# The top MLP of a CIN recommender kernel: layer 1 by batch rows, last norm applied after the product, last layer on VectorE

**Trace summary.** One profiled execution on the slowest core, in us unless ns is written; L12 is line 12 of the kernel. 1 busy time (PEld: TensorE's weight loads), 2 busy tenths in 40 slices (PEclk: granted clock), 3 DMA queues, 4 the chain that ended last, 5 costly groups with the idle time before them and its releaser, 6 DMA issues.

```text
span 293.6 us, 4999 instructions; the slowest of 8 cores (288.2 to 293.6 us)
## 1 busy us (share of the span) xinstructions
PE 277.5 (95%) x1298; PEld 223.3 (76%) x1298; DVE 246.1 (84%) x798; ACT 228.0 (78%) x780; POOL 221.9 (76%) x214
## 2 busy tenths in 40 slices
PE   3729999999999999999999999989999999999996
PEld 3726666588878888888888888868888888888885
DVE  5099694588798798899889988999898899889882
ACT  4204696798798788988988989859988888888831
POOL 5578400069879799998999999859999999999930
PEclk9969999999999999999999999999999999999999
DMA  6700966040000000000000000000000000000000
GB/s 145 192 4 7 306 220 195 10 176 0 2 1 2 0 2 0 1 1 2 0 1 1 2 0 1 2 2 0 1 3 0 0 0 4 0 0 0 4 0 0
DMA packets 4304, 9.48 MB, mean 32 GB/s; under 512 B 1357, under 2 KB 2083, under 8 KB 4276
## 3 DMA queue, kind: packets, MB, share of 16 engines
q1 hardware_dynamic: 3494, 8.98, 10.1%
q0 software_dynamic: 608, 0.16, 0.7%
q10 hardware_dynamic: 174, 0.03, 0.1%
HBM read 9.16 MB, written 0.00 MB: 31 GB/s over the span
## 4 chain that ended last, share of the span: by engine, by line
PE 67%; DVE 4%; issue 0%; ACT 0%
PE bank L836 21%; PE bank L838 21%; PE bank L837 21%; DVE ARENA L671 2%; PE bank L878 1%; PE bank L866 1%; PE bank L809 1%; PE bank L803 1%; PE bank L876 1%; PE bank L903 1%; DVE rb L604 0%; PE bank L897 0%; DVE ARENA L650 0%; DVE ra L602 0%; DVE ARENA L639 0%
## 5 line engine op out<-in xcount | busy, mean ns | idle before, releaser
L301 POOL TENSOR_TENSOR ARENA<-ARENA 128x512 f32<-128x512 f32 x188 | 195.0, 1066 | 22.4 <-ACT ARENA L449 17.6
L449 ACT ACTIVATE ARENA<-bank,emb 128x128 f32<-128x128 f32 x636 | 180.4, 386 | 20.9 <-PE bank L838 17.8
L671 DVE SCALAR_TENSOR_TENSOR ARENA<-bank,emb,ARENA 128x128 f32<-128x128 f32 x518 | 149.6, 344 | 5.6 <-PE bank L838 2.7
L836 PE MATMUL bank<-WH,PH 128*128 128x512 f32 x320 | 125.9, 394 | 0.0
L838 PE MATMUL bank<-WH,PL 128*128 128x512 f32 x320 | 123.5, 386 | 0.0
L837 PE MATMUL bank<-WL,PH 128*128 128x512 f32 x320 | 122.8, 384 | 0.0
L836 PEld LDWEIGHTS bank<-WH,PH 128*128 128x128 f32 x320 | 60.1, 188 | 13.0 <-ACT ARENA L449 0.4
L838 PEld LDWEIGHTS bank<-WH,PL 128*128 128x128 f32 x320 | 60.0, 188 | 12.3
L837 PEld LDWEIGHTS bank<-WL,PH 128*128 128x128 f32 x320 | 60.2, 188 | 11.2 <-issue 0.2
L735 PEld LDWEIGHTS bank<-eye,ARENA 128*112 128x112 f32 (+2 forms) x112 | 16.9, 184 | 20.0 <-issue 19.4
L393 ACT COPY ARENA<-bank 112x512 f32<-112x512 f32 (+2 forms) x28 | 16.2, 587 | 19.4 <-PE bank L735 18.2
(11 more groups left out here) (90 smaller groups left out, 144.3 us busy)
## 6 DMA issues: line engine op xcount, KB each, us to landing
ARENA<-in_w SPq DMA_DIRECT2D x8, 624.0 KB, 5.5
ARENA<-in_near SPq DMA_DIRECT2D x4, 256.0 KB
ARENA<-in_wt SPq DMA_DIRECT2D x1, 768.0 KB
ARENA<-in_wt SPq DMA_DIRECT2D x1, 512.0 KB
ARENA<-in_w0a SPq DMA_DIRECT2D x1, 448.0 KB
ARENA<-in_w0b SPq DMA_DIRECT2D x1, 448.0 KB
ARENA<-in_near SPq DMA_DIRECT2D x1, 320.0 KB
emb<-in_tbl,idx POOLq DMA_INDIRECT x19, 7.0
```

The costliest lines, as they stand in the source:

```text
L301: return nc.gpsimd.tensor_tensor(dst, one, two, ALU.add)
L449: ins = nc.scalar.activation(V[:, v % NV, O * i:O * i + O], U[place(g) % NRING][:, O * i:O * i + O], ACT.Copy, scale=X[:, m, u % D:u % D + 1])
L671: nc.vector.scalar_tensor_tensor(dst, U[place(g) % NRING][:, O * i:O * i + O], X[:, m, u % D:u % D + 1], ZERO[:] if fresh else accD[:, u % ...
L836: nc.tensor.matmul(dst, PH[:, k, d, :], WH[:, k, cols], start=True, stop=False)
```

**Timings so far.**

| | before |
|---|---|
| time, median of 3 (range) | 297.12 us (297.1 to 297.58) |
| the profiled execution, its own time | 295.67 us |
| its span on the slowest core | 293.6 us (cores 288.2 to 293.6) |
| TensorE matmul busy | 277.5 us, 95% |
| VectorE busy | 246.1 us, 84% |
| ScalarE busy | 228.0 us, 78% |
| GpSimd busy | 221.9 us, 76% |

**Task.**

```python
def cin(x, ws, bs):                          # x: batch x 39 fields x 16; three layers, 128 units each
    prev, logit = x, []
    for k in range(3):
        z = einsum('bmd,bhd->bdmh', x, prev).reshape(b, 16, -1)
        t = transpose(einsum('bdc,co->bdo', z, ws[k]) + bs[k], (0, 2, 1))
        t = t / sqrt(sum(t * t, axis=(-2, -1), keepdims=True))
        logit.append(t); prev = t
    return sum(concatenate(logit, axis=1), axis=-1)        # batch x 384

h = concatenate([cin(e, ...), dense_ctx], axis=1)          # batch x 400
h = maximum(h @ W_top1 + b_top1, 0)                        # 400 -> 512
h = maximum(h @ W_top2 + b_top2, 0)                        # 512 -> 256
y = h @ W_top3                                             # 256 -> 1
```

**Modification.** Layer 1 is computed batch on partitions, 512 features wide: H0B = context and bias + SN0 W + SN1 W, copied by ScalarE to H0; UB = (unscaled third sum) W; VectorE makes HS = UB * inv + H0 in four pieces. Each piece is transposed by TensorE and goes through ReLU on ScalarE (H1). Layer 2 is one 256-wide accumulation with its bias as a one-row product; layer 3 is one VectorE operation with accum_out, and Y is a column, stored from 128 partitions. GpSimd adds up all banks of the last step itself. Part of the third sum moves into step NU-2. The transposes of the first two sums come one step later.

```diff
-        BT2 = sb("BT2", [128, F2 // 128])
-        WT3 = sb("WT3", [128, F2 // 128])
+        WT3 = part(top_at + 2688 + F1, F2)
+        BT2 = part(top_at + 2688 + F1 + F2, F2 + BC)[0:1, :]
+        H0, HS = V[:, 0, :], V[:, 1, :]
+        H2, Y = V[:, 2, 0:F2], V[:, 2, F2:F2 + 1]
-        HB, S2B, H2B, YB = [PS[7], PS[3], *rest[0:2]], rest[2], rest[3:5], rest[5]
+        H0B, UB, S2B, H2B, HB = PS[7], PS[3], rest[4], rest[5], [*rest[0:3], PS[7]]
 # sync
-                             (BT2[:], a["bt2"]), (WT3[:], a["wt3"])):
+                             (BT2, a["bt2"]), (WT3, a["wt3"].to_broadcast([BC, F2]))):
             sp.wait_ge(y_ready, 1)
-            sp.dma_start(out, Y).then_inc(y_out, 16)
+            sp.dma_start(out.rearrange("o b -> b o"), Y).then_inc(y_out, 16)
 # gpsimd
-            for u in range(1, NU):
+            for u in range(1, NU - 1):
...
+            both(NU - 2)
+            first_pair(NU - 1)
+            fold(NU - 2)
+            finish(NU - 2)
+            second_pair(NU - 1)
+            both(NU - 1)
 # scalar: scale_s0, keep_sum, diagonal at u == D+4, D+5, D+6 (were D+3, D+4, D+5); at the end
             take_root(2)
-            keep_sum(4, 2, S2B[:, 0:BC])
-            for f in range(0, F1 // 128, 2):
+            act.wait_ge(h0_made, 1)
+            nc.scalar.copy(H0, H0B[:]).then_inc(h0_kept, 1)
+            for f in range(F1 // 128):
                 act.wait_ge(h1_made, f + 1)
-                nc.scalar.activation(H1[:, f, :], HB[f][:, 0:BC], ACT.Relu).then_inc(h1_scalar, 1)
-            act.wait_ge(h2_made, 1)
-            nc.scalar.activation(H2[:, 0, :], H2B[0][:, 0:BC], ACT.Relu, bias=BT2[:, 0:1]).then_inc(h2_scalar, 1)
-            act.wait_ge(y_made, 1)
-            nc.scalar.copy(Y, YB[0:1, 0:BC]).then_inc(y_ready, 1)
+                nc.scalar.activation(H1[:, f, :], HB[f][:, 0:BC], ACT.Relu).then_inc(h1_ready, 1)
 # vector
+                    if b == 2 and u == NU - 2:
+                        dve.wait_ge(squared, NU - SUMD)
+                        sum_parts(2, D // SUMD - 1, TT[:, (NU - SUMD - 1) % NTS, :]).then_inc(chain, 1)
...
+            nc.vector.reduce_sum(SR, TT[:, first:first + SUMD, :].rearrange("b s o -> b o s"),
+                                 axis=AX.X).then_inc(sum_ready, 1)
             dve.wait_ge(last_summed, 1)
             nc.vector.scalar_tensor_tensor(TT[:, (NU - 1) % NTS, :], LASTB[:, 0:O], inv[:, 1:2], BIAS[:, 1, :],
                                            ALU.mult, ALU.add).then_inc(t_ready, 1)
-            part_sum(NU - 2)
             sum_squares(2)
-            sum_parts(2, SR).then_inc(chain, 1)
+            dve.wait_ge(s_turned, 4)
+            nc.vector.tensor_copy(SN[:, 2, :], S2B[:, 0:BC]).then_inc(sn_ready, 1)
...
-            nc.vector.tensor_tensor(SU[:, 1, :], SR, TT[:, (NU - 1) % NTS, :], ALU.add).then_inc(sum_ready, 1)
...
-            nc.vector.tensor_scalar(DIAG[:, 1, :], EYE, rb[:, 2:3], rr[:, 2:3], ALU.mult, ALU.mult).then_inc(last_diag, 1)
-            for f in range(1, F1 // 128, 2):
-                dve.wait_ge(h1_made, f + 1)
-                nc.vector.tensor_scalar(H1[:, f, :], HB[f][:, 0:BC], 0.0, None, ALU.max).then_inc(h1_vector, 1)
-            dve.wait_ge(h2_made, 2)
-            nc.vector.tensor_scalar(H2[:, 1, :], H2B[1][:, 0:BC], BT2[:, 1:2], 0.0, ALU.add, ALU.max).then_inc(h2_vector, 1)
+            nc.vector.tensor_tensor(inv[:, 2:3], rb[:, 2:3], rr[:, 2:3], ALU.mult).then_inc(inv_ready, 1)
+            dve.wait_ge(inv_ready, 3)
+            dve.wait_ge(h0_kept, 1)
+            dve.wait_ge(u2_made, 1)
+            for f in range(F1 // 128):
+                cols = slice(128 * f, 128 * f + 128)
+                nc.vector.scalar_tensor_tensor(HS[:, cols], UB[:, cols], inv[:, 2:3], H0[:, cols],
+                                               ALU.mult, ALU.add).then_inc(h_ready, 1)
+            dve.wait_ge(h2_made, 1)
+            nc.vector.scalar_tensor_tensor(H2, H2B[:, 0:F2], 0.0, WT3, ALU.max, ALU.mult,
+                                           accum_out=Y).then_inc(y_ready, 1)
 # tensor: sum transposes at u == D+3, D+4, D+5 (were D+2, D+3, D+4); the tail (old one removed:
 #         sum_last_pair, first_layer, turn_sum(2), products of 128 columns, YB)
+            nc.tensor.matmul(H0B[:], CTX1, WT1C, start=True, stop=False)
+            nc.tensor.matmul(H0B[:], SN[:, 0, :], WT1[:, 0, :], start=False, stop=False)
             pe.wait_ge(d_item, d_items(NU))
+            nc.tensor.matmul(LASTB[:, 0:O], EYE, accD[:, (NU - 1) % 2, 0, :], start=True, stop=False)
+            nc.tensor.matmul(LASTB[:, 0:O], EYE, accD[:, (NU - 1) % 2, 1, :], start=False, stop=False)
+            pe.wait_ge(all_banks, NU)
+            for i in range(PER):
+                ins = nc.tensor.matmul(LASTB[:, 0:O], EYE, W[:, (NU - 1) % 2, 0, O * i:O * i + O],
+                                       start=False, stop=(i == PER - 1))
+            ins.then_inc(last_summed, 1)
+
+            nc.tensor.matmul(H0B[:], SN[:, 1, :], WT1[:, 1, :], start=False, stop=True).then_inc(h0_made, 1)
+            pe.wait_ge(sum_ready, 2)
+            nc.tensor.matmul(S2B[:, 0:BC], SR, EYE, start=True, stop=False)
+            pe.wait_ge(t_ready, NU)
+            nc.tensor.matmul(S2B[:, 0:BC], TT[:, (NU - 1) % NTS, :], EYE, start=False, stop=True).then_inc(s_turned, 1)
+            nc.tensor.matmul(H2B[:, 0:F2], BT2[:, F2:F2 + BC], BT2[:, 0:F2], start=True, stop=False)
             pe.wait_ge(sn_ready, 3)
+            nc.tensor.matmul(UB[:], SN[:, 2, :], WT1[:, 2, :], start=True, stop=True).then_inc(u2_made, 1)
+            def turn_h(f):
...
+                nc.tensor.transpose(HB[f][:, 0:BC], HS[:, 128 * f:128 * f + 128], EYE).then_inc(h1_made, 1)
+            def second_layer(f):
+                pe.wait_ge(h1_ready, f + 1)
+                return nc.tensor.matmul(H2B[:, 0:F2], H1[:, f, :], WT2[:, f, :], start=False, stop=(f == F1 // 128 - 1))
+            turn_h(0)
+            turn_h(1)
+            second_layer(0)
+            turn_h(2)
+            second_layer(1)
+            turn_h(3)
+            second_layer(2)
+            second_layer(3).then_inc(h2_made, 1)
```

More of the change, by code:

```diff
@@ L170, in cin_tower @@
         SQ = part(13056, 2 * O).rearrange("p (s o) -> p s o", s=2)
-        SU = part(13312, 2 * O).rearrange("p (s o) -> p s o", s=2)
+        SU = part(13312, O)
         S0, S0N, SR = part(13568, BC), part(13696, O), part(13824, O)
-        DIAG = part(13952, 2 * BC).rearrange("p (s b) -> p s b", s=2)
+        DIAG = part(13952, BC)
         SN = part(14208, 3 * BC).rearrange("p (s b) -> p s b", s=3)
-        H1 = V[:, 0, :].rearrange("p (f b) -> p f b", b=BC)
-        H2 = V[:, 1, 0:F2].rearrange("p (f b) -> p f b", b=BC)
-        Y = V[0:1, 2, 0:BC]
+        H0, HS = V[:, 0, :], V[:, 1, :]
+        H1 = V[:, 7, :].rearrange("p (f b) -> p f b", b=BC)
+        H2, Y = V[:, 2, 0:F2], V[:, 2, F2:F2 + 1]
         WHf, PHf = (t[:].bitcast(fp32) for t in (WH, PH))
@@ L223, in cin_tower @@
         eye_ready, s0_summed, s0_ready, s0_scaled = sem("eye_ready"), sem("s0_summed"), sem("s0_ready"), sem("s0_scaled")
-        last_summed, last_diag = sem("last_summed"), sem("last_diag")
+        last_summed, h0_made, h0_kept = sem("last_summed"), sem("h0_made"), sem("h0_kept")
+        u2_made, h_ready = sem("u2_made"), sem("h_ready")
         diag_ready, s_turned, sn_ready = sem("diag_ready"), sem("s_turned"), sem("sn_ready")
-        h1_made, h1_scalar, h1_vector = sem("h1_made"), sem("h1_scalar"), sem("h1_vector")
-        h2_made, h2_scalar, h2_vector = sem("h2_made"), sem("h2_scalar"), sem("h2_vector")
-        y_made, y_ready, y_out = sem("y_made"), sem("y_ready"), sem("y_out")
+        h1_made, h1_ready, h2_made = sem("h1_made"), sem("h1_ready"), sem("h2_made")
+        y_ready, y_out = sem("y_ready"), sem("y_out")
         block = ctx.enter_context(nc.Block())
@@ L348, in _ @@
                 finish(u - 1)
-                if u < NU - 1:
-                    fifth_bank(u)
+                fifth_bank(u)
+            both(NU - 2)
[4 more added lines that the diff above has]
+            both(NU - 1)
         @block.scalar
@@ L424, in scale_s0, with diagonal @@
                 nc.scalar.activation(S0N, TB[:, 2, :], ACT.Copy, scale=inv[:, 0:1]).then_inc(s0_scaled, 1)
-            def diagonal(k):
-                act.wait_ge(inv_ready, k + 1)
-                nc.scalar.activation(DIAG[:, k - 1, :], EYE, ACT.Copy, scale=inv[:, k:k + 1]).then_inc(diag_ready, 1)
+            def diagonal():
+                act.wait_ge(inv_ready, 2)
+                nc.scalar.activation(DIAG, EYE, ACT.Copy, scale=inv[:, 1:2]).then_inc(diag_ready, 1)
             def keep_sum(n, k, src):
@@ L463, in _ @@
                         take_root(1)
-                    if n == 2 and u == D + 3:
+                    if n == 2 and u == D + 4:
                         scale_s0()
-                    if n == 2 and u == D + 4:
+                    if n == 2 and u == D + 5:
```

(55 more changed lines are left out.)

**After the run.** The kernel now needs 1.5% more time.

| | before | after |
|---|---|---|
| time, median (range) | 297.11 us (296.68 to 297.58, 4 runs) | 301.49 us (300.81 to 302.65, 4 runs) |
| ratio | | 1.0151, 95% interval 1.0116 to 1.0186 |
| the profiled execution, its own time | 295.67 us | 301.58 us |
| span of its slowest core (all cores) | 293.6 us (288.2 to 293.6) | 299.6 us (294.6 to 299.6) |
| TensorE matmul busy | 277.5 us | 277.5 us |

The changed kernel is 1.5% slower, 4.4 us. The last two rows of the table say where: the computing tail is 0.9 us shorter, and what follows it 5.5 us longer.

What follows compares the result with a forecast made beforehand. The prediction took TensorE to bound the loop and one dependent chain to make up the tail. A tail gain of -1.0 us plus 0.4 for the store was rounded to -0.5, giving 296.6 us, range 295.8 to 297.5.

Steps and rivals of the forecast that it cites:

- the store: End of the tail: storing the result as 128 pieces of 4 bytes was charged 0.4 us.
- the load of the ids: Row used to price the store: a load of 128 rows that took 1.9 us to land.
- the strongest way to the other side: Scattered store costs 1.5 us, moved reduction delays last VectorE item by 0.3; kernel ends near 297.9 us; slower given 0.14.
- First half of the tail: From the end of the last bank (280.50 us) to the bias operation of L703 (284.10 before): no gain.
- TensorE's first two 512-wide products: Start of the tail: two fp32 products at 0.88 us each, ending at 282.26, just when VectorE has its last item.
- The six sums of the last step's parts: First half of the tail: six 128-wide sums at 0.27 us each, ending near 284.0.
- Second half of the tail: From L703's bias operation to the store, 7.91 us before: store issued at 291.0, 1.0 us earlier.
- The last 512-wide product and its hand-over: Second half of the tail, after the copy on VectorE: 0.88 us plus 0.15, ending at 287.0.
- The loop: TensorE-bound, its 320 three-pass banks left alone; no term for it in the sum.
- The transposes of the first two sums: In the loop: the shifted sum transposes move work of the same size.
- the reduction moved into the step before the last: Step 30: the moved reduction, 0.6 to 1.05 us, about fits VectorE's slack there.
- VectorE's slack: Step 30: VectorE idled 0.52 us before the next step's first bank and waited for TensorE within the step too.

**Why the prediction was wrong.**

- **Main cause, missed in size: the store.** The prediction charged 0.4 us for storing the result from 128 partitions in pieces of 4 bytes; it cost 5.4. That edit alone, put into the kernel before, took it from 297.0 to 302.4 us; taken back out of the changed kernel, with the column turned into a row first, it left 297.45 us (ratio to before 1.0029). In the profiles of before and after SyncE's last wait grew from 0.9 to 6.4 us, and nothing comes after that wait which could hide it. With the 128 pieces 64 bytes apart in HBM the wait was 1.1 us and the changed kernel took 297.1.
- **The step that failed** was to price the store by the nearest row at hand, the load of the ids: 128 rows that landed in 1.9 us. That row has as many pieces, but they are larger (19.5 KB in 128), and each is written into a partition of its own. Here 128 pieces of 4 bytes were written side by side into the same 512 bytes of HBM, and it is this, not their number or size alone, that took the time: 512 or 64 bytes apart the same pieces landed in 1.4 us. The runs do not show what happens inside those 5 us. The prediction did name the costly store as the strongest way to the other side, but with 1.5 us for it, a figure that no measurement of the kernel before gives. It gave slower only 0.14, and ended its range at 297.5 us, short of the 297.9 of this rival. No row of before had a store of this kind, so the honest range was a wider one.
- The Trainium skill, page "DMA: Bandwidth & Descriptors", section "Anatomy of one DMA — SWDGE (gpsimd) path", says of DMAs that GpSimd issues that the completion waits until the last byte is confirmed in the target memory. This store is issued by SyncE. The trace agrees on where the time lies: the packets were through by 293.8 us, the landing came at 299.3. By that section's fixed cost, about 2.0 us, the store would have taken an estimated 0.4 us more than the 1.6 of before, and by that the kernel would not be slower; the measured 6.8 decides. The Trainium skill, same page, section "Specifications", says that below 512 bytes the DMA engine reads, changes and writes back. No run shows that step, and the cost did not go by size: pieces of 4 bytes were slow packed together (6.8 us) and not slow apart (1.4 us).
- **First half of the tail: right in sum, by two misses that offset each other.** No gain was forecast from the end of the loop to the last step's bias operation. TensorE's first two 512-wide products were to take 1.76 us; they and the wait for VectorE's last item took 2.11 (281.88 to 283.99). The six sums of the last step's parts were to take 1.62 us and took 1.34. From the end of the loop's last bank to the bias operation of the last step it was 3.6 us before (280.50 to 284.10) and 3.5 after (281.88 to 285.37).
- **Second half of the tail: right, with 0.2 us missing.** A gain of 1.0 us was forecast up to the store's issue. From that bias operation to the store it took 7.9 us before and 7.1 after, and with the 0.1 of the first half the gain is 0.9. The last 512-wide product and its hand-over took 1.2 us rather than 1.03 (287.26 to 288.45), and that is most of what was missing.
- **The loop: a small miss.** The transposes of the first two sums, one step later, were to move work of the same size, and the reduction moved into the step before the last was to fit into VectorE's slack. The loop became 0.2 to 0.3 us longer on seven of eight cores. The later transposes took away a wait of 1.4 us, but two waits of 0.3 and 1.0 us for PSUM banks came in its place. On core 3, 0.09 us of the loss stood before these transposes and 0.23 four steps later, and it stayed 0.23 to the end. So the moved reduction cost the loop nothing, and where the 0.23 us come from stays open: the summed waits are no longer than before.
- The account, on the core of both profiles: -0.95 (tail) + 5.55 (store, from its issue to the end of the span) + 0.23 (loop) + 1.17 (ahead of the loop) = 6.0 us, the difference of the two spans. The 1.17 us need not come from the change: in the kernel before with the store alone changed, the first bank of the slowest core stood 1.39 us later than in the kernel before. Without them it is 4.8, against 4.4 between the medians. That the tail got shorter rests on the profiles alone: with the pieces 512 bytes apart the changed kernel's ratio to before was 0.9985, interval 0.9952 to 1.0018, no gain clear of noise.

**What to carry to other kernels.**

Nothing hides the last store: the time from its issue to its landing counts in full, and a layout that saves a microsecond of computing can lose several there. Ask of a store where its pieces fall in HBM, not only how many there are: 4-byte pieces side by side cost 5.8 to 6.8 us of waiting here, while one row of 512 bytes, or the same pieces 64 bytes apart, cost 0.8 to 1.1. Turning a column into a row, one product with the identity and one copy, took 0.75 us.

**What the runs showed of the hardware.**

- 128 writes of 4 bytes: landed in 6.1 to 7.1 us into 512 contiguous bytes (16 cores of two kernels), in 1.4 us at distances of 512 or 64 bytes (16 cores). The runs do not tell whether neighbours are written one after another or what unit they share, only that pieces 64 bytes apart are free of it. Both kinds of store showed 144 packets on the queue.
- The cost is invisible in every busy column: the DMA engines' share was 0.14 and 0.05 for two stretches of 0.4 us and then nothing for over 5 us, and it was 0.18 and 0.02 for the spaced pieces that landed in 1.4 us. Only the wait of the issuing queue and the time to landing show it.
- Issuing 128 pieces took SyncE 0.35 us, one piece 0.26; the wait was 1.1 us for 128 spaced pieces, 0.8 to 0.9 for one.
